# Two expert layers: tokens sorted by expert pair, moved once, and finished tiles scattered back to token order

## The edit

All 32 tiles are routed at once. Each token belongs to one of 28 unordered pairs of experts; tokens are sorted by pair, with no padding, and each row (now 144 wide: 128 channels, 8 routing weights, its token number) is scattered once. A pass is a pair of (tile of sorted rows, expert present in it); at most 91 occur, and their list is computed on the chip. SyncE loads the rows of each pass with an address from a register, VectorE weighs the product of the hidden layer with the routing weight of the pass's expert and adds each pass's result to the tile's sum in SBUF, again at an address from a register. A finished tile is scattered by GpSimd to a buffer in token order; when all have landed, the buffer is loaded in four pieces and added to x. In the second layer each piece is stored to the output when it is added. The zeros of the attention layer go.

```diff
@@ attend
-            sp.wait_ge(s_clear, 2)
-            for gi, k in enumerate(TILES):
-                sp.dma_start(scr.xg[gi].rearrange("(k p) c -> p k c", p=P),
-                             zeros[:, :].unsqueeze(1).to_broadcast([P, k, P])).then_inc(s_zeroed, 16)
...
@@ moe
+PAIRS = E * (E - 1) // 2
+NPASS = 2 * NT + PAIRS - 1
+NPIECE = NT // PIECE
+HALF = NT // 2
+NXIN = 8
+BACK = 8
...
         @block.sync
         def _(sp):
-            for gi in range(NG):
-                sp.wait_ge(s_scat[gi], 16 * 2 * GROUPS[gi] * (layer + 1))
...
+            sp.wait_ge(s_plan, 1)
+            sp.wait_ge(s_scat, landed)
+            for n in range(NPASS):
+                if n >= NXIN:
+                    pair = (n - NXIN) // 2
+                    sp.wait_ge(s_gturn, pair + 1)
+                    sp.wait_ge(s_mine, pair + 1)
+                row = sp.value_load(row_at[0:1, n:n + 1], min_val=0, max_val=(NT - 1) * P)
+                sp.dma_start(xin[:, n % NXIN, :], scr.xg[bass.ds(row, P), :]).then_inc(s_load[n % NXIN], 16)
...
+            sp.wait_ge(s_back, landed)
+            for i in range(NT // BACK):
+                some = slice(i * BACK, (i + 1) * BACK)
+                sp.dma_start(y[:, i * BACK * P:(i + 1) * BACK * P].rearrange("p (t c) -> p t c", t=BACK),
+                             out_rows[:, some, :]).then_inc(s_home[i], 16)
+            if out is not None:
...
+                    sp.wait_ge(s_add, i + 1)
+                    sp.dma_start(kept[:, some, :], g.x[:, some, :]).then_inc(s_out, 16)
+                sp.wait_ge(s_out, 16 * (NT // BACK))
 
         @block.gpsimd
         def _(pool):
...
+            pool.wait_ge(s_weight, 1)
+            pool.wait_ge(s_slot, 1)
+            for t in range(NT):
+                pool.indirect_dma_start(scr.xg, bass.IndirectOffsetOnAxis(slot[:, t:t + 1], 0), xr[:, t, :],
+                                        None).then_inc(s_scat, 16)
+
+            pool.wait_ge(s_rid, 16)
+            for t in range(NT):
+                pool.wait_ge(s_sum, min(2 * t + PAIRS + 1, NPASS))
+                pool.indirect_dma_start(scr.xd, bass.IndirectOffsetOnAxis(ids[:, t, 0:1], 0), y[:, t * P:(t + 1) * P],
+                                        None).then_inc(s_back, 16)
...
         @block.tensor
+            turn(0)
+            turn(1)
+            for q in range(NPIECE):
+                router(q)
+                if q + 2 < NPIECE:
+                    turn(q + 2)
...
+            pe.matmul(before, earlier[:, :], chosen[:, :], start=True, stop=True)
+            pe.matmul(total, g.ones[:, :], chosen[:, :], start=True, stop=True).then_inc(s_pos, 1)
...
             def turn_rows(j):
-                wait_used(pe, s_gT, j - 1)
+                wait_used(pe, s_gT, j)
...
         @block.scalar
-                if n >= 2:
-                    take_y(n - 2)
...
         @block.vector
+            dve.wait_ge(s_tables, 2)
+            for q in range(NPIECE // 2 + 1):
+                take_turned(q)
+            find_best(0)
+            for q in range(NPIECE // 2 + 1, NPIECE):
+                take_turned(q)
+            find_best(1)
+            count_pairs()
+            weigh()
+            dve.wait_ge(s_carry, 2)
+            place_all()
+            dve.wait_ge(s_tables, 6)
+            plan()
...
+            def scales(j):
+                n = min(2, NPASS - 2 * j)
+                at0 = 2 * j % NXIN
+                wait_used(dve, s_scale, j - 1)
+                dve.tensor_tensor(mine[:, j % 2, 0:n, :], xin[:, at0:at0 + n, COL_W:COL_W + E],
+                                  which[:, 2 * j:2 * j + n, :], ALU.mult).then_inc(s_mine, 1)
+                dve.wait_ge(s_mine, j + 1)
+                dve.tensor_reduce(scale[:, 2 * j:2 * j + n], mine[:, j % 2, 0:n, :], AX.X,
+                                  ALU.add).then_inc(s_scale, 1)
 
             def product(n):
                 dve.wait_ge(s_silu, n + 1)
+                dve.wait_ge(s_scale, n // 2 + 1)
                 wait_used(dve, s_hturn, n - 1)
-                dve.tensor_tensor(hs[:, n % 2, :], gate[:, n % 2, :], ps_h[n % 2][:, 1, :], ALU.mult).then_inc(s_h, 1)
+                dve.scalar_tensor_tensor(out=hs[:, n % 2, :], in0=gate[:, n % 2, :], scalar=scale[:, n:n + 1],
+                                         in1=ps_h[n % 2][:, 1, :], op0=ALU.mult, op1=ALU.mult).then_inc(s_h, 1)
 
+            def add(n):
+                row = dve.value_load(row_at[0:1, n:n + 1], min_val=0, max_val=(NT - 1) * P)
+                dve.wait_ge(s_y, n + 1)
+                wait_used(dve, s_sum, n)
+                tile = y[:, bass.ds(row, P)]
+                dve.tensor_tensor(tile, tile, ps_y[n % 2][:, 0:P], ALU.add).then_inc(s_sum, 1)
...
+            for n in range(NPASS):
+                if n % 2 == 0 and n + 2 < NPASS:
+                    take_rows(n // 2 + 1)
+                product(n)
+                if n % 2 == 0 and n + 2 < NPASS:
+                    scales(n // 2 + 1)
+                if n >= 2:
+                    add(n - 2)
...
+            for i in range(NT // BACK):
+                dve.wait_ge(s_home[i], 16)
+                xs = g.x[:, i * BACK:(i + 1) * BACK, :].rearrange("p t c -> p (t c)")
+                dve.tensor_tensor(xs, xs, y[:, i * BACK * P:(i + 1) * BACK * P], ALU.add).then_inc(s_add, 1)
...
@@ build
-        moe_layer(nc, g, ins, scr, "moe2", 1, False)
-        store(nc, out, g.x, "stored_out")
+        moe_layer(nc, g, ins, scr, "moe2", 1, False, out)
```

More of the change, by code:

```diff
@@ L837, in _ @@
             chunk_pairs(dve, body)
[L840 to L846, removed]
+PAIRS = E * (E - 1) // 2
+ROW0 = [i * (E - 1) - i * (i - 1) // 2 for i in range(E)]
+NPASS = 2 * NT + PAIRS - 1
+COL_W, COL_ID, ROW = P, P + E, 144
 PIECE = 4
+NPIECE = NT // PIECE
+HALF = NT // 2
+NXIN = 8
+BACK = 8
 WE = 3 * F
-ADD_AFTER, ADD_EVERY = 8, 2
@@ L852, in moe @@
-def moe(nc, g, ins, scr, phase, layer, norm_next):
+def moe(nc, g, ins, scr, phase, layer, norm_next, out=None):
     with ExitStack() as ctx:
         m = Mem(nc, ctx, phase)
-        NG = len(GROUPS)
         wall = g.w_all[:, :, :].rearrange("p e f -> p (e f)")
-        xn = m.sb("xn", [P, NT, P])
-        xnc = m.sb("xnc", [P, 2, CH])
+        xr = m.sb("xr", [P, NT, ROW])
+        xnc = m.sb("xnc", [P, 3, CH])
         earlier = m.sb("earlier", [P, P])
         rank = m.sb("rank", [P, E])
[L862 to L881, removed]
@@ new lines, in moe @@
+        first = m.sb("first", [P, NT])
+        lane = m.sb("lane", [P, 1])
+        names = m.sb("names", [P, E])
+        unit = m.sb("unit", [P, NT * E])
+        logits = m.sb("logits", [P, NT, E])
+        left = m.sb("left", [P, HALF, E])
+        at = m.sb("at", [P, HALF, E])
+        hot = m.sb("hot", [P, 2, NT, E])
+        best = m.sb("best", [P, 2, NT])
+        index = m.sb("index", [P, 2, NT])
+        both = m.sb("both", [P, NT, E])
+        carry = m.sb("carry", [P, PAIRS, NT + 1])
@@ L882, in moe @@
+        member = m.sb("member", [P, PAIRS, NT + 1])
+        place = m.sb("place", [P, PAIRS, NT + 1])
+        picked = m.sb("picked", [P, PAIRS, NT])
+        chosen = m.sb("chosen", [P, PAIRS])
+        ends = m.sb("ends", [P, PAIRS])
+        base = m.sb("base", [P, PAIRS])
+        slot_f = m.sb("slot_f", [P, NT])
+        slot = m.sb("slot", [P, NT], mybir.dt.uint32)
         gap = m.sb("gap", [P, 2, NT])
+        tanh = m.sb("tanh", [P, 2, NT])
         weight = m.sb("weight", [P, 2, NT])
-        xg = m.sb("xg", [P, 2, TMAX, P])
+        part = m.sb("part", [P, 2, NT, E])
@@ new lines, in moe @@
+        upper = m.sb("upper", [P, NT, PAIRS])
+        lower = m.sb("lower", [P, NT, PAIRS])
+        meet = m.sb("meet", [P, NT, E, E])
+        needed = m.sb("needed", [P, NT * E])
+        upto = m.sb("upto", [P, NT * E])
+        passed = m.sb("passed", [P, NT * E])
+        spot = m.sb("spot", [P, 1])
+        tile_no = m.sb("tile_no", [P, 1])
+        expert = m.sb("expert", [P, 1])
+        none = m.sb("none", [P, 1])
+        code = m.sb("code", [P, 2])
+        spread = m.sb("spread", [P, 2, P])
@@ L885, in moe @@
+        row_at = m.sb("row_at", [P, NPASS], mybir.dt.int32)
+        w_at = m.sb("w_at", [P, NPASS], mybir.dt.int32)
+        which = m.sb("which", [P, NPASS, E])
+        ids = m.sb("ids", [P, NT, 2], mybir.dt.uint32)
+        xin = m.sb("xin", [P, NXIN, ROW])
+        mine = m.sb("mine", [P, 2, 2, E])
+        scale = m.sb("scale", [P, NPASS])
         xgT = m.sb("xgT", [P, 3, 2 * P])
@@ L888, in moe @@
         hT = m.sb("hT", [P, 3, MF * P])
-        ysb = m.sb("ysb", [P, 4, P])
-        yg = m.sb("yg", [P, 2, GMAX, P])
+        y = m.sb("y", [P, NT * P])
         ps_t = m.ps("ps_t", [P, CH])
         ps_r = m.ps("ps_r", [P, CH])
-        ps_g = [m.ps(f"ps_g{i}", [P, CH]) for i in range(2)]
+        ps_g = m.ps("ps_g", [P, CH])
+        ps_p = m.ps("ps_p", [P, CH])
         ps_h = [m.ps(f"ps_h{i}", [P, 2, F]) for i in range(2)]
         ps_y = [m.ps(f"ps_y{i}", [P, CH]) for i in range(2)]
```

(222 more changed lines are left out.)

134 lines of the change are left out of this document (33 added, 101 removed).

## The computation

```python
x = x + ffn(_layernorm(x), gate_w, w1, w2, w3)        # twice in the program

def ffn(hidden_states, gate_w, w1, w2, w3):
    x = hidden_states.reshape(-1, H)
    probs = softmax(x @ gate_w)
    top_w, top_i = top_k(probs, 2)
    top_w = top_w / sum(top_w)
    route[token, top_i] = top_w
    for e in range(E):
        h = silu(x @ w1[e]) * (x @ w3[e])
        out = out + route[:, e:e + 1] * (h @ w2[e])
    return out
```

## The kernel as it stood

| | before |
|---|---|
| time, median of 3 | 2177.28 us (2177.16 to 2181.92) |
| profiled execution: own time / span | 2180.85 / 2179.1 us |
| mean granted TensorE clock | 0.806 |
| PE busy | 1437.8 us (66%) |
| DVE busy | 1566.6 us (72%) |
| ACT busy | 961.2 us (44%) |
| POOL busy | 293.4 us (13%) |
| scatters of rows (POOL, L969) | 128, mean 963 ns |
| gathers of results (POOL, L981) | 128, mean 946 ns |
| up-products of the passes (PE, L1050) | 368 matmuls, mean 628 ns |

### Its profile

One profiled execution on the slowest core, in us unless ns is written; L12 is line 12 of the kernel. 1 busy time (PEld: TensorE's weight loads), 2 busy tenths in 40 slices (PEclk: granted clock), 3 DMA queues, 4 the chain that ended last, 5 costly groups with the idle time before them and its releaser, 6 DMA issues. The chain is left out here.

```text
span 2179.1 us, 43662 instructions
## 1 busy us (share of the span) xinstructions
PE 1437.8 (66%) x15364; PEld 779.0 (36%) x15364; DVE 1566.6 (72%) x3010; ACT 961.2 (44%) x2183; POOL 293.4 (13%) x331
## 2 busy tenths in 40 slices
PE   4589999999999999858993740000000187758992
PEld 2115544444444444446662430000000033355661
DVE  5498888887888887254454747998999899844442
ACT  4407777776777778723552731002222100023551
POOL 6000000000000000035534000000000000045633
PEclk9759999999999999957997755555555598858996
DMA  3461111111111100113322158004223100014322
GB/s 98 119 172 27 27 27 28 27 34 44 30 27 28 27 3 3 50 48 117 109 63 54 63 117 192 0 0 71 49 48 57 49 0 0 0 45 122 109 64 79
DMA packets 142707, 121.30 MB, mean 56 GB/s; under 512 B 18273, under 2 KB 122018, under 8 KB 142114
## 3 DMA queue, kind: packets, MB, share of 16 engines
q1 hardware_dynamic: 102194, 85.19, 15.8%
q10 hardware_dynamic: 32112, 16.54, 3.2%
q0 software_dynamic: 8192, 16.79, 2.6%
HBM read 60.85 MB, written 46.68 MB: 49 GB/s over the span
## 5 line engine op out<-in xcount | busy, mean ns | idle before, releaser
L704 DVE TENSOR_REDUCE att_negmax<-att_ps_max 128x1 f32<-128x1024 f32 x512 | 613.9, 1221 | 111.6 <-PE att_ps_max L575 90.9
L692 ACT ACTIVATE att_probs<-att_ps_prob 128x512 f32<-128x512 f32 x1024 | 561.2, 598 | 244.0 <-PE att_ps_prob L590 232.5
L575 PE MATMUL att_ps_max<-av_k_op,av_q_op 81*32 81x512 bf16 x4096 | 417.3, 403 | 43.9 <-DMA av_q_op<-terms_q 19.9
L590 PE MATMUL att_ps_prob<-av_q_op,av_k_op 99*32 99x512 bf16 x4096 | 406.6, 384 | 9.3 <-ACT att_probs L692 1.2
L607 PE MATMUL att_ps_acc<-att_probs,att_vq 128*32 128x256 f32 x4096 | 308.2, 381 | 0.0
L1777 PE MATMUL out_ps_y<-all_bo_row,all_ones 1*128 1x128 f32 x2 | 0.8, 481 | 439.3 <-PEq L104 439.3
L1050 PE MATMUL moe_moe_ps_h<-all_w_all,moe_moe_xgT 128*128 x368 | 200.4, 628 | 5.9 <-DVE moe_moe_xgT L1200 5.7
L1205 DVE TENSOR_TENSOR moe_moe_hs<-moe_moe_gate,moe_moe_ps_h 128x256 f32<-128x256 f32 x184 | 77.5, 421 | 168.8 <-ACT moe_moe_gate L1103 164.8
L575 PEld LDWEIGHTS att_ps_max<-av_k_op,av_q_op 81*32 81x32 bf16 x4096 | 109.6, 97 | 184.1 <-DVE att_negmax L704 80.5
L590 PEld LDWEIGHTS att_ps_prob<-av_q_op,av_k_op 99*32 99x32 bf16 x4096 | 107.9, 95 | 174.6 <-ACT att_probs L692 132.2
L1777 PEld LDWEIGHTS out_ps_y<-all_bo_row,all_ones 1*128 1x128 f32 x2 | 0.5, 304 | 439.6 <-issue 439.6
(11 more groups left out here) (232 smaller groups left out, 2037.0 us busy)
## 6 DMA issues: line engine op xcount, KB each, us to landing
expert_out<-moe_moe_ysb ACTq DMA_DIRECT2D x184, 64.0 KB
av_k_op<-terms_k SPq DMA_DIRECT2D x48, 216.0 KB
av_q_op<-terms_q SPq DMA_DIRECT2D x144, 72.0 KB
moe_moe_xg<-expert_rows SPq DMA_DIRECT2D x40, 256.0 KB, 4.7
solve_M_and_windows<-solve_X SPq DMA_DIRECT2D x16, 256.0 KB, 3.4
solve_M_and_windows<-solve_k SPq DMA_DIRECT2D x16, 256.0 KB, 4.3
terms_q<-qkv_parts_q SPq DMA_DIRECT2D x8, 384.0 KB, 2.6
terms_k<-qkv_parts_k SPq DMA_DIRECT2D x8, 384.0 KB, 3.2
```

Of the source, the lines that this page charges most:

```text
L575: mm = pe.matmul(ps_max[c * STRIP:(c + 1) * STRIP, a % 2, k * CH:(k + 1) * CH], q_op[s][0:R_ALL, h, at:at + STRIP], k_op[s][0:R_ALL, h, k ...
L590: mm = pe.matmul(ps_prob[c * STRIP:(c + 1) * STRIP, j % 2, :], k_op[s][0:R_END, h, at:at + STRIP], q_op[s][0:R_END, h, half * CH:(half + 1 ...
L692: act.activation(probs[:, j % PROBS, :], ps_prob[:, j % 2, :], ACT.Exp).then_inc(s_exp, 1)
L704: dve.tensor_reduce(negmax[:, s % 2, a:a + 1], ps_max[:, a % 2, :], AX.X, ALU.max, negate=True).then_inc(s_maxed, 1)
```

## Timing with the edit

Run time went up by 0.79%.

The changed kernel takes 2194.44 us (median of 10 runs, 2192.77 to 2196.79). The kernel before, with more runs now, takes 2177.82 us (median of 10, 2169.70 to 2181.92). The ratio is 1.0079, interval 1.0065 to 1.0093: slower by about 17 us.

The account below looks back on a forecast made before the run. TensorE was taken to limit the passes, with scatter and passes becoming serial. Starts +46, one pass less -4, tails -20, zeros -2 gave +20 us on 2177.3: 2197 us, range 2168 to 2234.

Parts of the forecast that it names:

- The first pass comes 23 us later in each layer, 46 in all: Start of each expert layer: one routing 40 us, 32 serial scatters 41, landing, load and transposes 7; first pass at 88 us.
- One pass less gives back 2 us a layer: Passes of each expert layer, 92 before at 1.74 us each: one fewer saves 2 us a layer, 4 in the sum.
- The named risk: Passes, slow side: VectorE and SyncE may not keep up with a register load in each pass; 0.2 us a pass, 36 us.
- The first layer's end saves 7 us: First layer's tail: no gathers, instead one last scatter (3 us), four 512 KB loads (12 us) and adds; some 7 us sooner.
- The second layer's end saves 13 us, with the closing of the block still behind the stores: Second layer's tail, 40.8 us before: stores now piece by piece, the block's closing still behind them; ends 13 us sooner.
- The zeros count for 2 us: Attention layer: the zeros no longer written there save 2 us.
- the way to a faster kernel that the prediction named: Slots at 33 us, passes at 1.66 us, tails saving 10 us more: 2159 us; chance of faster by over 0.3% 0.20.

## Looking back

### Why the prediction was right

The main cause of the 17 us: one scatter of all 4096 rows, 32 indirect transfers at 1.27 us each, now stands alone between routing and passes in each layer. With the rows stored by plain transfers in its place the kernel took 2133.6 us instead of 2194.4, and with the 32 scatters put back beside the passes, into a buffer that nobody reads, 2134.1 us. So the wait for the last scatter costs 30 us a layer, and the scatters' work nothing that can be seen. In the kernel before there were twice as many scatters, but TensorE did not stand still for them once the passes ran (busy 39.94 us in the 40 from 2020 to 2060 us): of the 64 of the second layer, 36 were issued while groups were being routed and 28 after the first pass had begun.

- *The first pass comes 23 us later in each layer, 46 in all* (slots at 40 us, 41 us of scatter, 7 us for landing, load and transposes: 88 us against 65.2). Measured 89.0 and 90.3 us, 48.8 us in all. In the second layer the parts were 39.2 us to the slots, 41.5 us to the end of the last scatter's issue and 8.2 us from there. Right, in mechanism and size. The Trainium skill says under "SWDGE vs HWDGE vs iDMA" of "DMA: Bandwidth & Descriptors" that descriptors of GpSimd's transfers are computed by software on its cores. The trace fits this, in that each scatter keeps GpSimd busy for 0.97 us and the next one starts 0.30 us behind it; what the 0.97 us are spent on it does not show.
- *One pass less gives back 2 us a layer.* It did not: 91 passes took 161.2 and 161.6 us, 92 had taken 159.9 and 160.1. A pass went from 1.74 to 1.77 us, which cost more than the pass saved: 2.8 us more in both layers where 4 less were forecast. The named risk, that VectorE and SyncE fall behind with a register to load in each pass, did not come about: VectorE was busy 23.4 us in 40 (register loads are not counted in that), and SyncE issued eight row loads in 8.0 us where eight passes take 14. TensorE stayed busy throughout (40.00 us in 40). What adds the 0.03 us to a pass was not tried and stays open.
- *The first layer's end saves 7 us.* From the last product to the last statistics 25.9 us became 18.5, 7.4 less.
- *The second layer's end saves 13 us, with the closing of the block still behind the stores.* This step failed: it saved 21.3 us, and the first layer a further 5.9 us between its last statistics and the next block. The closing is not a fixed 7 us. In the kernel before, GpSimd's last gather was issued 9.3 and 9.4 us before the next block or store could begin, and GpSimd's closing instruction (DRAIN) ended 8.6 and 8.5 us behind that issue; every engine waited for it. The changed kernel issues its last indirect transfer 17 us before the end, so the DRAIN is over 11 us before the other engines are done, and the first layer closes in 0.7 us. One late scatter added in each layer took 12.7 us more: 6.4 and 5.3 us at the two closings, 5.4 us of DRAIN in each and 1 us for the scatter's landing in the first. So the saving is tied to the late indirect transfer. In the blocks of the kernel before that issue none, GpSimd's DRAIN ended within 0.2 us of its last work, so late work of any kind is not enough. What GpSimd does during the 5.4 us the profile does not show. The second layer's end saved 8.3 us more than forecast; 5.3 of them are this closing, and 2.5 lie in the four 512 KB loads, put at 12 us: they took 9.5 us, from the first issue (2175.85) to the addition that follows the last (2185.39).
- *The zeros count for 2 us.* The first layer began 1.3 us sooner, but the unchanged layer between the two was also 2.4 us shorter, so single traces do not resolve it.

The errors offset: 14.6 us too little credited at the ends, 9.6 us too little charged at the starts and in the passes together. The predicted 2197 us against 2194.4 is closer than its terms, which is partly luck. Of the way to a faster kernel that the prediction named (slots at 33 us, passes of 1.66 us, ends that save 10 us more) only the ends came about.

### What to carry to other kernels

A transfer that is halved in number can still cost more if it becomes the only work between two stages: count what ran beside it before, and price the wait for its last piece, not its total. Sorting all rows at once makes the first consumer depend on every producer; here the 30 us between a complete list of passes and the last landed row, twice, outweighed all that the change saved at the ends. When a stage ends with indirect transfers from GpSimd, look at the idle time before the next block and at GpSimd's DRAIN: with plain loads behind the last indirect transfer the closing was hidden, which was worth 5 to 6 us a layer here.

### What the runs showed of the hardware

A block closed 6.6 to 7.1 us after VectorE's last work where GpSimd had issued an indirect transfer shortly before (7.5 to 9.4 us from the end of its issue), and 0.7 us after it where the last one lay 17 us back. GpSimd's DRAIN at the closing ended 2.7 us behind the last issue in the kernel with 32 indirect transfers in a layer (rows stored plainly), 5.3 us with 64, and 8.6 us in the kernel before with 128; whether the number sets the length was not tried by itself. Rows of 576 bytes scattered as fast as rows of 512: 0.97 us against 0.96 for 128 rows. A load of 72 KB at an address from a register was issued about every microsecond by SyncE, its landing taking 1.9 us.
